# Selective state space layer: projection on centred rows with a late root, last norm through a centred W_out, last state summed by VectorE

**Profiler page.** One profiled execution on the slowest core, in us unless ns is written; L12 is line 12 of the kernel. 1 busy time (PEld: TensorE's weight loads), 2 busy tenths in 40 slices (PEclk: granted clock), 3 DMA queues, 4 the chain that ended last, 5 costly groups with the idle time before them and its releaser, 6 DMA issues.

```text
span 286.8 us, 5848 instructions; the slowest of 8 cores (283.2 to 286.8 us)
## 1 busy us (share of the span) xinstructions
PE 233.3 (81%) x2314; PEld 204.9 (71%) x2314; DVE 183.7 (64%) x382; ACT 160.5 (56%) x372; POOL 97.8 (34%) x112
## 2 busy tenths in 40 slices
PE   7887949554795198878999999999998869897882
PEld 5666837443683176868899999999997867696652
DVE  0022999999989954622453702394799796989841
ACT  1014777773337815563527313455895867998914
POOL 0010288600000000004332423032259938999900
PEclk9999989995789669979999999999999998999997
DMA  7999999600000000000970000002600004200000
GB/s 144 281 336 322 334 312 307 231 0 2 0 3 0 0 2 5 2 2 17 288 284 2 1 2 0 2 0 40 257 2 0 3 0 88 63 1 0 2 18 18
DMA packets 7402, 24.21 MB, mean 84 GB/s; under 512 B 896, under 2 KB 2880, under 8 KB 6608
## 3 DMA queue, kind: packets, MB, share of 16 engines
q1 hardware_dynamic: 7376, 23.85, 26.7%
HBM read 23.55 MB, written 0.29 MB: 83 GB/s over the span
## 4 chain that ended last, share of the span: by engine, by line
PE 30%; DVE 9%; POOL 7%; issue 5%; ACT 3%; ACTq 0%; POOLq 0%; DVEq 0%
PE ps_layers L1025 8%; PE ps_layers L1037 8%; POOL scratch L1559 5%; DVE scratch L1451 4%; PE ps_layers L1011 2%; POOL scratch L1406 2%; PE ps_layers L995 1%; PE ps_layers L1247 1%; DVE scratch L1506 1%; PE ps_layers L1280 1%; PE ps_layers L1255 1%; PE ps_layers L1262 1%; PE ps_layers L134 1%; PE ps_layers L1339 1%; PE ps_layers L1295 1%
## 5 line engine op out<-in xcount | busy, mean ns | idle before, releaser
L1431 ACT ACTIVATE scratch<-scratch 128x124 f32<-128x124 f32 x128 | 38.9, 394 | 3.9 <-DVE scratch L1506 2.2
L1506 DVE TENSOR_TENSOR_SCAN scratch<-scratch,ps_layers 128x512 f32<-128x512 f32 x32 | 37.3, 1203 | 0.6 <-PE ps_layers L1317 0.6
L1144 POOL TENSOR_TENSOR scratch<-scratch 128x512 f32<-128x512 f32 x16 | 20.1, 1280 | 48.0 <-DVE scratch L1118 44.5
L688 DVE SCALAR_TENSOR_TENSOR scratch<-scratch,vec 128x256 f32<-128x256 f32 x72 | 30.1, 476 | 4.8 <-ACT scratch L540 4.3
L1537 POOL MEMSET scratch<- 128x48 f32 x1 | 0.1, 148 | 77.6 <-POOLq L276 77.6
L364 POOL TENSOR_SCALAR scratch<-scratch 128x1 f32<-128x1 f32 (+30 forms) x31 | 19.4, 627 | 17.2 <-ACT scratch L596 14.4
L393 PE MATMUL ps_layers<-scratch 128*128 128x256 f32 x96 | 23.1, 395 | 1.4 <-DMA scratch<-in_Wkqv 1.4
L1559 POOL TENSOR_TENSOR scratch<-scratch,w_up_early 128x512 f32<-128x512 f32 x16 | 17.9, 1121 | 14.1 <-DVE scratch L1506 13.1
L393 PEld LDWEIGHTS ps_layers<-scratch 128*128 128x128 f32 x96 | 18.6, 200 | 4.5 <-DMA scratch<-in_Wkqv 1.9
L1118 DVE SCALAR_TENSOR_TENSOR scratch<-scratch,ps_layers 128x512 f32<-128x512 f32 x16 | 10.3, 682 | 15.4 <-ACT scratch L1069 15.4
L1406 POOL TENSOR_TENSOR scratch<-scratch 128x512 f32<-128x512 f32 x18 | 19.8, 1105 | 0.0
(11 more groups left out here) (215 smaller groups left out, 543.6 us busy)
## 6 DMA issues: line engine op xcount, KB each, us to landing
scratch<-in_Wkqv SPq DMA_DIRECT2D x1, 3072.0 KB, 18.8
scratch<-in_x_and_W SPq DMA_DIRECT2D x4, 512.0 KB, 7.7
w_up_early<-in_W_up SPq DMA_DIRECT2D x4, 512.0 KB, 20.9
w_down_early<-in_W_down SPq DMA_DIRECT2D x4, 512.0 KB, 22.3
scratch<-in_W_up SPq DMA_DIRECT2D x4, 512.0 KB, 9.2
scratch<-in_W_down SPq DMA_DIRECT2D x4, 512.0 KB, 10.5
scratch<-in_Wg SPq DMA_DIRECT2D x1, 1024.0 KB, 20.9
scratch<-in_Wo SPq DMA_DIRECT2D x1, 1024.0 KB, 24.4
```

The lines of the kernel that those rows point to most:

```text
L688: dve.scalar_tensor_tensor(own, padded[n % 2][:, kind * SEQ:(kind + 1) * SEQ, j:j + L], tap_weight(kind, n, j), own, ALU.mult, ALU.add).th ...
L1144: pool.tensor_tensor(self.gated[s % GATED], self.gated[s % GATED], self.shares_sb[i][:, e:e + 1].broadcast_to([P, FC, P]), ALU.mult).then_ ...
L1431: a = act.activation(out[:, c, :, 1:L], self.delta[i].rearrange("p c (q l) -> p c q l", l=L)[:, c, :, 1:L], ACT.Exp, scale=self.neg_a[:, w ...
L1506: dve.tensor_tensor_scan(state, self.factor[s % FACTORS].rearrange("p a b -> p (a b)"), self.input_bank(s), 0.0, ALU.mult, ALU.add).then_i ...
```

**Starting point.**

| what | us |
|---|---|
| median of 3 runs (290.26 to 290.7) | 290.51 |
| the profiled execution's own time | 288.62 |
| its span, slowest core | 286.8 |
| busy: PE, DVE, ACT, POOL | 233.3, 183.7, 160.5, 97.8 |
| half 0: root begun (chain) / u read by TensorE | 183.03 / 193.30 |
| half 1: centring begun / u read by TensorE | 220.64 / 235.24 |
| normalising product of half 1, 128x256 (DVE L148) | 1.33 |
| copy of the turned sum, 128x512 (DVE L1517) | 0.69 |
| last square, 128x256 (ACT L129) | 0.42 |
| last variance (PE L134) | 0.71 |
| last root (ACT L141, L144) | 0.37, 0.31 |
| last product (PE L1587) | 1.16 |
| last tanh, both (ACT L1596) | 0.62 |

**Task.**

```python
# tokenizer, delta-rule attention and an 8-expert layer come first; h is [64, 32, 256]
h = h + L1_attn(layernorm(h))        # the state space layer
h = h + L1_ffn(layernorm(h))         # tanh(x @ weight @ aux1 @ aux2 + bias)
# L1_attn:
xi, res = split(x @ W_in, 2)                       # 512 + 512 columns
u = silu(causal_depthwise_conv(xi, 4 taps) + conv_b)
delta_r, Bm, Cm = split(u @ W_x)                   # 16, 16, 16
delta = softplus(delta_r @ W_dt + b_dt)
h_t = exp(delta * A) * h_(t-1) + delta * Bm * u    # 16 states per channel
y = (sum over states of h_t * Cm + u * D) * silu(res)
return y @ W_out
```

**Change tried.** The inputs of the convolution are projected from centred rows, while square and variance are made; VectorE multiplies them by the root out of PSUM. The convolution sums lie in PSUM, and tanh and u go by pairs of channel groups. The roots of the other norms, and z ahead of softplus, lie in PSUM as well. In the tail the output bank of half 1 opens with the centred residual, and W_out is centred over its columns (mean by VectorE during the experts, subtraction by ScalarE late), so that the bank holds the centred rows at once; the mean is added to the residual aside, the last root multiplies behind the last product. The last state is added by VectorE to the sum in PSUM, the one before it is weighed and gathered in halves, and ScalarE scales the last input and copies the second turned sum.

```diff
-    def pe_inputs(self, pe, i):
+    def pe_inputs(self, pe, i, part):
+        if part == 0:
+            if i == 0:
+                pe.wait_ge(self.loads.ssm, 64)
+            else:
+                pe.wait_ge(self.z_ready, i)
+                pe.wait_ge(self.state_ready, AFTER)
+            pe.wait_ge(self.norm.centred_or_normed, 2 * i + 1)
+        pieces = range(part * IC // 2, (part + 1) * IC // 2)
+        mm = self.project(pe, self.norm.centred[i], 0, pieces, self.SMALL)
+        if part:
+            mm.then_inc(self.proj_summed, 1)
...
+    def act_conv(self, act, i):
         for c in range(IC):
+            if c % 2 == 0:
+                act.wait_ge(self.padded_ready, 2 * i + c // 2 + 1)
             w = self.mem.cols["ssm_conv"] + c * (CONV + 1)
-            act.activation(self.conv[:, c, :], ps[:, c * P:(c + 1) * P], ACT.Identity,
+            act.activation(self.conv(i, c // 2)[:, c % 2].rearrange("p (q l) -> p q l", l=L),
+                           self.padded[:, c * SPB:(c + 1) * SPB, CONV - 1:], ACT.Identity,
                            bias=self.mem.vec[:, w + CONV:w + CONV + 1],
                            scale=self.mem.vec[:, w + CONV - 1:w + CONV]).then_inc(self.proj_read, 1)
...
+    def dve_inputs(self, dve, i):
+        dve.wait_ge(self.proj_summed, self.SUMMED["inputs", i])
+        dve.wait_ge(self.norm.root_step, 2 * (i + 1))
...
+        for pair in range(2):
+            c = 2 * pair
+            dve.tensor_tensor(
+                self.padded[:, c * SPB:(c + 2) * SPB, CONV - 1:].rearrange("p (c q) l -> p c q l", q=SPB),
+                self.ps[:, self.SMALL, c * P:(c + 2) * P].rearrange("p (c q l) -> p c q l", c=2, l=L),
+                self.norm.root[i].rearrange("p (q l) -> p q l", l=L).unsqueeze(1).broadcast_to([P, 2, SPB, L]),
+                ALU.mult).then_inc(self.padded_ready, 1)
+
+    def dve_taps(self, dve, i, pair):
+        for j in range(CONV - 1):
+            for c in (2 * pair, 2 * pair + 1):
...
+                own = self.conv(i, c // 2)[:, c % 2].rearrange("p (q l) -> p q l", l=L)
+                dve.scalar_tensor_tensor(own, self.padded[:, c * SPB:(c + 1) * SPB, j:j + L],
+                                         self.mem.vec[:, w:w + 1], own, ALU.mult, ALU.add).then_inc(self.conv_step, 1)
...
+    def pe_open_out(self, pe):
+        pe.wait_ge(self.residual, 1)
+        for m in range(KD):
+            pe.matmul(self.ps[:, self.OUT, m * P:(m + 1) * P], self.mem.cst["ident"], self.norm.centred[1][:, m, :],
+                      start=(m == 0), stop=False)
...
+    def act_centre_w_out(self, act):
+        act.wait_ge(self.w_mean_step, 3)
+        for k in range(IC):
+            a = act.activation(self.w_out_centred[:, k], self.mem.w_out[:, k], ACT.Identity,
+                               bias=self.minus_w_mean[:, k:k + 1])
+        a.then_inc(self.w_centred, 1)
...
+    def dve_add_last(self, dve, c):
+        if c == 0:
+            dve.wait_ge(self.last_weighed, 1)
+            dve.wait_ge(self.y_summed, SUBS * STATES - 1)
+        weighed = self.weighed[(SUBS * STATES - 1) % Y_BUFFERS][:, c, :]
+        dve.tensor_tensor(weighed, weighed, self.ps[:, self.SUMS, c * P:(c + 1) * P],
+                          ALU.add).then_inc(self.last_weighed, 1)
...
+    def act_late_square(self, act, out_summed, out):
+        act.wait_ge(out_summed, SUBS)
+        act.activation(self.norm.squared[1], out, ACT.Square).then_inc(self.norm.is_squared, 1)
...
# TensorE, half 1
             turn(AFTER + 1, AFTER + 3)
+            ssm.pe_inputs(pe, 1, 0)
             ssm.norm.variance(pe, 1)
+            ssm.pe_inputs(pe, 1, 1)
             turn(AFTER + 3, AFTER + 4)
-            gather(0, 1)
-            ssm.pe_inputs(pe, 1)
-            gather(1, 3)
+            gather(0, 3)
...
-            keep_warm(1, moe.UP[1])
+            ssm.pe_open_out(pe)
             ssm.pe_out(pe, 1)
-            last.pe_mean(pe, 1)
-            last.norm.variance(pe, 1)
-            last.pe_sum(pe, 1)
+            ssm.pe_old_mean(pe)
+            last.pe_late_variance(pe)
+            for m in range(KD):
+                last.pe_late_sum(pe, m)
+            ssm.pe_out_mean(pe)
# ScalarE, tail
+            ssm.act_keep_sum(act, 1)
+            ssm.act_centre_w_out(act)
             last.act_tanh(act, 0)
             act.preload_act_table_set(LOG_AND_EXP)
-            last.norm.square(act, 1)
-            last.norm.invert_root(act, 1)
+            last.act_late_square(act, ssm.out_summed, ps[:, ssm.OUT, 0:KD * P].rearrange("p (k t) -> p k t", k=KD))
+            last.act_late_root(act)
             act.preload_act_table(ACT.Tanh)
-            last.act_tanh(act, 1)
+            last.act_late_tanh(act)
# VectorE, half 1, and tail
-            states(AFTER + 1, AFTER + 2)
+            states(AFTER + 1, AFTER + 3)
+            ssm.dve_inputs(dve, 1)
             ssm.norm.scale(dve, 1)
-            states(AFTER + 2, AFTER + 4)
-            for j in range(CONV - 1):
-                ssm.dve_tap(dve, 1, j)
+            ssm.dve_taps(dve, 1, 0)
+            ssm.dve_taps(dve, 1, 1)
+            ssm.dve_u(dve, 1, 0)
             ssm.dve_gate(dve, 1)
-            ssm.dve_u(dve, 1)
+            ssm.dve_u(dve, 1, 1)
+            states(AFTER + 3, AFTER + 4)
...
             ssm.dve_weigh_last(dve)
-            ssm.dve_out(dve, 1)
+            ssm.dve_add_last(dve, 0)
+            ssm.dve_add_last(dve, 1)
+            for c in range(IC):
+                ssm.dve_out_last(dve, c)
+                if c + 2 < IC:
+                    ssm.dve_add_last(dve, c + 2)
             last.dve_add(dve, 0)
-            ssm.dve_residual(dve, 1)
-            last.norm.centre(dve, 1)
-            last.norm.scale(dve, 1)
-            last.dve_add(dve, 1)
+            last.dve_late_centred(dve, ps[:, ssm.OUT, 0:KD * P].rearrange("p (k t) -> p k t", k=KD))
+            last.dve_late_scale(dve)
+            ssm.dve_add_mean(dve, last.norm.centred[1])
+            last.dve_late_add(dve)
```

More of the change, by code:

```diff
@@ L107, in __init__ @@
         self.xn = [mem.part([P, KD, width]) for _ in range(pieces)]
-        self.root = [mem.part([P, width]) for _ in range(pieces)]
+        variance = ps[:, var_bank, 0:width]
+        self.root = [mem.part([P, width]) if keep_root else variance for _ in range(pieces)]
         self.mean_or_var_summed, self.centred_or_normed, self.is_squared, self.root_step = named(
@@ L1163, in __init__ @@
         self.padded = part([P, IC * SPB, L + CONV - 1])
-        self.conv, self.tanh, self.soft = (part([P, IC, P]) for _ in range(3))
+        self.tanh, self.soft = (part([P, IC, P]) for _ in range(2))
         self.u2, self.gate2, self.delta, self.delta_u = (
@@ L1168, in __init__ @@
         self.diag_d, self.turned_sum = (mem.w_a[:, k].rearrange("p (c t) -> p c t", t=P) for k in range(KD))
+        self.w_out_centred = mem.w_b[:, 0:2].rearrange("p a b -> p (a b)").rearrange("p (c d) -> p c d", d=D)
+        self.w_mean, self.minus_w_mean = (part([P, IC]) for _ in range(2))
         self.b_c = [part([BC, P]) for _ in range(SUBS)]
@@ L1225, in pe_mean @@
         if i:
[L1226 to L1227 removed]
+            pe.wait_ge(self.gate_ready, i)
+            pe.wait_ge(self.tokens_kept, 2)
         self.norm.mean(pe, i)
[L1230 to L1234 removed]
+    def pe_inputs(self, pe, i, part):
[10 more added lines that the diff above has]
+            mm.then_inc(self.proj_summed, 1)
     def pe_gates(self, pe, i):
@@ L1241, in pe_gates, with project @@
             pe.wait_ge(self.tokens_kept, 1)
-        self.project(pe, i, IC, self.GATES)
-    def project(self, pe, i, first, bank):
-        for c in range(IC):
+        pe.wait_ge(self.norm.centred_or_normed, 2 * (i + 1))
+        self.project(pe, self.norm.xn[i], IC, range(IC), self.GATES).then_inc(self.proj_summed, 1)
+    def project(self, pe, x, first, pieces, bank):
+        for c in pieces:
             for k in range(KD):
                 mm = pe.matmul(self.ps[:, bank, c * P:(c + 1) * P],
-                               self.mem.w_in[:, k, (first + c) * P:(first + c + 1) * P], self.norm.xn[i][:, k, :],
+                               self.mem.w_in[:, k, (first + c) * P:(first + c + 1) * P], x[:, k, :],
                                start=(k == 0), stop=(k == KD - 1))
-        mm.then_inc(self.proj_summed, 1)
+        return mm
     def pe_delta_b_c(self, pe, i):
-        pe.wait_ge(self.u_ready, i + 1)
         for k in range(IC):
+            if k % 2 == 0:
+                pe.wait_ge(self.u_ready, 2 * i + k // 2 + 1)
             mm = pe.matmul(self.ps[0:BC + DT_RANK, self.SMALL, 0:P], self.mem.w_x[:, k, :], self.u2[i][:, k, :],
@@ L1281, in pe_gather, with pe_gather_in_halves @@
                            start=False, stop=(n == STATES - 1))
+        mm.then_inc(self.y_summed, 1)
+    def pe_gather_in_halves(self, pe, s):
+        weighed = self.weighed[s % Y_BUFFERS].rearrange("p a b -> p (a b)")
+        for half in range(2):
+            pe.wait_ge(self.weighed_ready, s + 1 + half)
```

(83 more changed lines are left out.)

148 lines of the change are left out of this document (85 added, 63 removed).

**Predicted.** TensorE was to set the pace while the experts run, VectorE and GpSimd once half 1 enters the state space. 2 + 1.04 + 3.1 - 1 = 5.1 us, taken as 4.9: 285.6 us, range 283.4 to 288.0.

**Effect.** Change in run time: -3.8%.

The changed kernel takes 279.23 us (median of 4 runs, 278.42 to 280.78) against 290.38 us (median of 4, 288.92 to 290.7), a ratio of 0.962 with a 95% interval of 0.958 to 0.967: 11.15 us less where 4.9 were forecast, and below the forecast range. Measured again beside the experiments it came to 0.964 (0.959 to 0.969). On the chips of the experiments one die was at times held at a lower TensorE clock, so a ratio is given only where such runs could be left out, and durations of stages come from cores that were not touched.

What follows compares the result with a forecast made beforehand.

Steps and rivals of the forecast that it cites:

- 2 us until GpSimd works again in half 1: Entering half 1: faster taps and the new order, less a root product and a scan behind the taps, save GpSimd 2 us.
- 1.04 us in its run behind: GpSimd in half 1: its last scaling goes to ScalarE, 1.04 us less.
- 3.1 us in the tail: After GpSimd's last weighing: 4.6 us saved, less about 1.5 us for ScalarE reaching the square late, leaves 3.1 us.
- 1 us lost in half 0: Half 0: taps lie behind the root product and ScalarE step, TensorE waits for u; about 1 us lost.
- The gain at the taps: Twelve convolution taps entering half 1: in PSUM they run at the undisturbed rate or better, 2 to 3 us less.
- nearly gapless: GpSimd in half 1: hardly any gaps from the end of its starving up to its last weighing.
- the new order: Entering half 1: projection no longer waits for root and normalising product, tanh and u go by pairs; about 1 us less.
- 0.9 us for the product by the root: Entering half 1: a product with the root, taken out of PSUM, costs 0.9 us.
- one scan behind the taps: Entering half 1: one scan moves behind the taps, counted against the gain there, with no size of its own.
- From last weighing to output the prediction had 2.7 us: Tail: from the end of GpSimd's last weighing to the output product's end, cut from 5.05 to about 2.7 us.
- 1.5 us late to the square: Tail: ScalarE, with added work, reaches the late square about 1.5 us after the output is there.
- The open table load of 1.28 us: Tail, between output product and last addition: the tanh table load of 1.28 us comes into the open.

**Why the prediction was wrong.**

Forecast were 4.9 us less, 11.15 came. The forecast was a sum of four terms: 2 us until GpSimd works again in half 1, 1.04 us in its run behind, 3.1 us in the tail, and 1 us lost in half 0. Measured were 4.62, 1.43, 2.86 and 1.10 us gained. Three steps failed. The gain at the taps was mis-sized, as the time taken for undisturbed was itself disturbed: 2 to 3 us were counted, it is 3.1. The run of GpSimd was taken as nearly gapless, and TensorE's lower clock, behind which part of its gaps lay, was left out. And half 0 had the wrong sign.

The main cause of the outcome is the entry of half 1 into the state space layer: from its centring to the end of GpSimd's last weighing the slowest core takes 46.11 us in place of 52.16. The largest single part of that is the place of the convolution sums, PSUM in place of SBUF: with them alone put back into SBUF the stretch takes 50.73 us, 4.62 more, and the kernel 0.981 of its first time in place of 0.962 to 0.964.

- **The taps**, the twelve steps of the convolution on VectorE. The prediction took their undisturbed time from half 0, 4.28 us, and so counted 2 to 3 us for PSUM. Half 0 was itself disturbed: its first taps ran beside a product on GpSimd. Undisturbed they take 3.2 us in either memory, so half 1 gains 3.1 us. The mechanism was right; the term was mis-sized, by reading an average where single stretches (1.0 us a tap beside GpSimd, 0.29 us without) were to be had.
- **TensorE's clock.** It was not in the prediction at all; the prediction called GpSimd nearly gapless from its taking up to its last weighing, but its gaps there made 1.91 us. Before, TensorE waited 2.60 us for u of half 1 and then ran at a granted clock of 0.67, the mean of 0.50 and 1.00, over the next stretch (236 to 240 us), the chain to delta among its work. With the sums back in SBUF the wait was 3.17 us and the clock behind it 0.50, the lower of its two levels, 1.2 GHz; with the same wait filled by 7 idle products the clock stayed at 1.00 and the run fell from 36.89 to 34.97 us, though the taps stayed slow. So short taps paid twice: 2.7 us directly, 1.9 us in the clock (1.1 to 2.3 in the eight cores). In the kernel before the clock fell in five cores of eight; on the one core where it never fell in this stage the run took 35.40 us, and 36.40 on the slowest core. So about 1.0 us of that core's 1.43 is the clock, and 0.4 us is not (an estimate from these two cores and the 34.97 us after the change). The Trainium skill, TensorE: Matmul & The Clock Gate, section What's actually happening, says that the throttled state is the default and activity releases it; the trace agrees, 0.50 behind an idle wait and 1.00 behind the same wait filled with work.
- **The late root and the moved scan.** The prediction counted 1 us for the new order, with tanh and u by pairs, against 0.9 us for the product by the root and one scan behind the taps; with the taps it came to 2 us until GpSimd works again. It was 4.62. The product by the root takes 0.76 us. The taps begin 1.8 us sooner than before, and 2.2 us sooner than in the changed kernel with the root alone put back ahead of the projection. The moved scan did not delay GpSimd, as the prediction had it: GpSimd takes up 2.6 us behind the end of the taps before and 2.9 after. The scan left one weighing more for later, and moved with it the moment at which GpSimd runs dry. This last is read from the two traces.
- **GpSimd's run behind.** Forecast 1.04 us, for the last scaling given to ScalarE; measured 1.43. That the two are near each other is luck. The instructions behind the taking up did not become fewer: 22 weighings and 10 scalings before, 23 and 10 after, one weighing in halves. The run is shorter because its gaps, 1.91 us before, closed to 0.1. What the moved scaling is worth by itself was not tried.
- **Half 0.** Forecast 1 us lost, as its taps come behind the product by the root; measured 1.1 us gained. Counted from the centring of half 0, the taps began 1.2 us later, took 3.20 us in place of 4.26, as they were no longer beside GpSimd, and ended 0.15 us later; TensorE had no wait for u. So the entry of half 0 stayed as long as it was, and the gain lies behind it: z ahead of softplus, moved to PSUM. The step that takes max(z, 0) and adds took 1.61 us beside GpSimd and takes 0.69. With z alone back in SBUF 0.94 us of the gain was lost again. The change named this move, and the prediction passed over it.
- **The tail.** Forecast 3.1 us, measured 2.86 (11.49 to 8.63 us from the last weighing to the last addition), so the sum held, but by luck, two errors against each other. From last weighing to output the prediction had 2.7 us; it took 4.26, of which TensorE takes 1.03 us to gather the halves and 2.02 us for the sixteen output matmuls. And ScalarE, said to come 1.5 us late to the square, came as the output was there: it was free at 269.56, 4.3 us behind the last weighing as forecast, and the output was summed at 269.50. The open table load of 1.28 us was right. The tail was not undone in an experiment; this is read from the two traces. On four other cores of the kernel before this stretch took 12.23 to 12.41 us, as its last product took 1.91 to 2.08 us in place of 1.16.

Not explained singly: of the 6.05 us between before and after in the entry and the run, 3.12 go back when the sums return to SBUF and the root goes ahead of the projection, both at once (3.1 to 3.8 in the eight cores). The other 2.9 us lie in the rest of the change: tanh and u by pairs, the moved scan, TensorE's order, z in PSUM (with z alone back in SBUF the run took 0.44 us more), and the clock that stayed at 1.00 behind them. They were not taken apart.

**What to carry to other kernels.**

Where GpSimd works beside VectorE, look for VectorE steps with both tensors in SBUF and move one operand or the running sum to PSUM; price the step from stretches in which GpSimd was idle, not from another pass that may have been disturbed too. Where a chain on another engine makes TensorE wait, look at the granted clock behind the wait, and on every core: shortening or filling the wait can be worth nearly as much as the chain itself (1.9 us beside 2.7 here), and one core can show a stage at full clock that another runs at half. Gains in one chain don't add; undo them singly and together before sharing out the sum.

**What was not expected of the hardware.**

A tap of 128x128 that took 0.27 us alone took 1.0 us beside GpSimd, nearly the length of one GpSimd instruction (1.04 to 1.14 us), so short VectorE instructions pay more for their length than long ones: a 128x512 step went from 0.69 to 1.61 us. The same taps accumulated in PSUM took 3.20 us for twelve with GpSimd at work throughout. The length of the last wait did not settle TensorE's clock. Behind one of 2.60 to 2.62 us it was 0.50 in five cores of one execution and 1.00 in the other three; behind one of 3.17 to 3.20 us it was 0.50 in all eight; behind 3.2 us of idle products it was 1.00 in all eight. It also fell with no long wait at all: with the root early and the sums in SBUF, TensorE waited 0.35, 0.79 and 0.77 us between short products, and the projection behind them ran at 0.50 in six cores of eight, at 1.00 in two. An idle float32 product of 128x256 took 0.445 us (5.34 us for 12).
